# Subtracting the softmax maxima on TensorE in six of sixteen tiles of a Perceiver block

### What does this kernel compute?

```python
# cross attention, 16 heads of 8, causal: only the first 64 rows of the context count
q = layernorm(x) @ Wq + bq;  k, v = ctx @ Wk + bk, ctx @ Wv + bv
logits = where(causal, einsum("bqhd,bkhd->bhqk", q, k) / sqrt(8), -inf)
x = x + einsum("bhqk,bkhd->bqhd", softmax(logits), v) @ Wo + bo
# linear attention, 128 features per head
q, k, v = split(layernorm(x) @ W_qkv.T)
q_p, k_p = elu(q @ proj) + 1, elu(k @ proj) + 1
kv, z = einsum(k_p, v), 1 / (q_p . k_p.sum() + 1e-8)
x = x + (q_p @ kv * z) @ W_out.T + b_out
# feed-forward 128 -> 352 -> 128, every operand quantised blockwise to FP4 and back
h = silu(fp4(y) @ fp4(w_gate)) * (fp4(y) @ fp4(w_up))      # y = layernorm(x)
x = x + fp4(h) @ fp4(w_down)
```

### What was edited?

In tiles 5, 7, 9, 11, 13 and 15 `x_sub` is gone. ScalarE rounds the maxima to bf16 (`x_mhigh`), GpSimd takes what is left, also as bf16 (`x_mlow`), and TensorE adds both parts, multiplied by minus the identity, onto the scores in the bank (`x_shift`: four bf16 matmuls of 128 by 512). The exponential reads the bank and writes SBUF; the bank is held until it ends. `xmax` has two buffers instead of one. The static orders of all five engines are rewritten as well: the first lines of the order of TensorE are shown, those of the other engines are left out. The idle passes go from 72 to 62.

```diff
 
...
         kblk = sb("kblk", [P, 2, 2, HP, S])
-        xmax = sb("xmax", [P, H])
+        xmax = sb("xmax", [P, 2, H])
+        mhigh = sb("mhigh", [P, 2, H], BF16)
+        mlow = sb("mlow", [P, 2, H], BF16)
+        negb = sb("negb", [P, P], BF16)
         prob = sb("prob", [P, 2, H * S])
         probT = sb("probT", [P, 2, HP, P])
...
+            return sum(t in SHIFT for t in range(n))
+
         def feature(p, c):
             which, units, at = (FEATURES if p < LATE else FEATURES_LATE)[c]
...
-            f_store(1); l_place(7); f_store(2); f_store(3); f_store(4); f_store(5); f_store(6); f_store_last(14)
+            l_place(0); l_place(1); l_place(2); l_place(3); l_place(4); f_store(0); l_place(5); l_place(6)
+            f_store(1); f_store(2); l_place(7); f_store(3); f_store(4); f_store(5); f_store(6); f_store_last(14)
             f_store_last(15)
...
 
+            def x_mlow(t):
+                pool.wait_ge(sem["x_mhigh"], shifted(t) + 1)
+                pool.wait_ge(sem["x_shift"], shifted(t - 1))
+                pool.tensor_tensor(mlow[:, t % 2, :], xmax[:, t % 2, :], mhigh[:, t % 2, :], ALU.subtract).then_inc(
+                    sem["x_mlow"], 1)
+
             def l_res(p):
                 pool.wait_ge(sem["x_done"], p + 1)
...
                 if t == 0:
-                    pe.wait_ge(sem["mask_made"], 2)
+                    pe.wait_ge(sem["mask_made"], 3)
                 pe.wait_ge(sem["x_qT"], p + 1)
                 if t == 0:
                     pe.wait_ge(sem["x0_kblk"], 1)
                 pe.wait_ge(sem["x_kblk"], 2 * t + 1)
                 bank = scores(t)
-                take(("LF", 0) if t in SPARE else "XS", "x_sub", t + 1)
+                if t in SHIFT:
+                    take(("LF", 0) if t in SPARE else "XS", "x_p", t + 1)
+                else:
+                    take(("LF", 0) if t in SPARE else "XS", "x_sub", t + 1 - shifted(t))
                 for b in range(2):
                     for g in range(2):
                         pe.matmul(bank[half[b], 512 * g:512 * g + 512], identb[half[g], half[g]],
@@ -510,6 +529,18 @@
                                          qT[half[g], p % 2, P * s + S * b:P * s + S * b + S],
                                          kblk[half[g], s, b, :, :], start=False, stop=True, skip_group_check=True)
                 last.then_inc(sem["x_s_psum"], 1)
+
+            def x_shift(t):
+                n = shifted(t)
+                pe.wait_ge(sem["x_mhigh"], n + 1)
+                pe.wait_ge(sem["x_mlow"], n + 1)
+                bank = scores(t)
+                for part in (mhigh, mlow):
+                    for g in range(2):
+                        last = pe.matmul(bank[:, 512 * g:512 * g + 512], negb[:, :],
+                                         part[:, t % 2, HP * g:HP * g + HP].unsqueeze(2).to_broadcast([P, HP, S]),
+                                         start=False, stop=True, skip_group_check=True)
+                last.then_inc(sem["x_shift"], 1)
 
             def x_probT(t):
...
-            busy_first(8); x_k(0); x_v(0); x_k(1); x_inT(0); x_v(1); x_q(0); busy_first(2); x_scores(0)
-            x_scores(1); o_bias(); x_k(2); busy_first(2); x_k(3); busy_first(1); x_probT(0); x_inT(1)
...
+            busy_first(8); x_k(0); x_v(0); x_k(1); busy_first(1); x_inT(0); busy_first(2); x_q(0); busy_first(2)
+            x_scores(0); x_scores(1); x_k(2); busy_first(2); x_inT(1); busy_first(2); x_q(1); x_v(1); x_probT(0)
...
-                act.wait_ge(sem["x_sub"], t + 1)
-                act.activation(prob[:, t % 2, :], prob[:, t % 2, :], ACT.Exp, scale=SCALE).then_inc(sem["x_p"], 1)
+                if t in SHIFT:
+                    act.wait_ge(sem["x_shift"], shifted(t) + 1)
+                    if t > 1:
+                        act.wait_ge(sem["x_pT_psum"], t - 1)
+                    act.activation(prob[:, t % 2, :], scores(t), ACT.Exp, scale=SCALE).then_inc(sem["x_p"], 1)
+                else:
+                    act.wait_ge(sem["x_sub"], t + 1 - shifted(t))
+                    act.activation(prob[:, t % 2, :], prob[:, t % 2, :], ACT.Exp, scale=SCALE).then_inc(sem["x_p"], 1)
+
+            def x_mhigh(t):
+                act.wait_ge(sem["x_max"], t + 1)
+                act.wait_ge(sem["x_shift"], shifted(t - 1))
+                act.activation(mhigh[:, t % 2, :], xmax[:, t % 2, :], ACT.Copy).then_inc(sem["x_mhigh"], 1)
 
             def x_pT(t):
                 act.wait_ge(sem["x_pT_psum"], t + 1)
...
-                dve.wait_ge(sem["x_sub"], t)
-                dve.tensor_reduce(xmax[:, :], heads(scores(t)), AX, ALU.max).then_inc(sem["x_max"], 1)
+                if t > 1:
+
+                    if t - 2 in SHIFT:
+                        dve.wait_ge(sem["x_mlow"], shifted(t - 1))
+                    else:
+                        dve.wait_ge(sem["x_sub"], t - 1 - shifted(t - 1))
+                dve.tensor_reduce(xmax[:, t % 2, :], heads(scores(t)), AX, ALU.max).then_inc(sem["x_max"], 1)
 
             def x_sub(t):
                 dve.wait_ge(sem["x_max"], t + 1)
                 if t > 1:
                     dve.wait_ge(sem["x_pT_psum"], t - 1)
                 dve.tensor_tensor(heads(prob[:, t % 2, :]), heads(scores(t)),
-                                  xmax[:, :].unsqueeze(2).to_broadcast([P, H, S]), ALU.subtract).then_inc(
+                                  xmax[:, t % 2, :].unsqueeze(2).to_broadcast([P, H, S]), ALU.subtract).then_inc(
                     sem["x_sub"], 1)
 
             def x_ro(p):
...
                 dve.wait_ge(sem["k_loaded"], 16)
                 dve.tensor_copy(identb[:, :], ident).then_inc(sem["mask_made"], 1)
+                dve.tensor_scalar(negb[:, :], ident, -1.0, None, ALU.mult).then_inc(sem["mask_made"], 1)
                 dve.tensor_copy(maskb[:, :], con[:, CAUSAL:CAUSAL + S]).then_inc(sem["mask_made"], 1)
```

More of the change, by code:

```diff
@@ L63 @@
 EARLY = 2
+SHIFT = (5, 7, 9, 11, 13, 15)
 EVENTS = """
@@ L67 @@
 small_made mask_made ones_made zeroed bo_psum bo_made pst_high pst_made qw_steps fT_psum fT_ready
-x0_norm x_stats x_mv x_pre x_pow x_norm x_inT_psum x_inT x_q_psum x_k_psum x_qT x_kT x_v_psum x_v x_kblk x0_kblk x_s_psum x_max x_sub x_p
+x0_norm x_stats x_mv x_pre x_pow x_norm x_inT_psum x_inT x_q_psum x_k_psum x_qT x_kT x_v_psum x_v x_kblk x0_kblk x_s_psum x_max x_sub x_mhigh x_mlow x_shift x_p
 x_pT_psum x_pT x_o_psum x_ro x_on x_onT_psum x_onT x_out_psum x_res x_done
@@ L187, in scores, with shifted @@
             return LF[:, 0:1024] if t in SPARE else XS[:, :]
+        def shifted(n):
+            return sum(t in SHIFT for t in range(n))
         def feature(p, c):
@@ L429, in _ @@
[L429 to L442, removed]
+            x_rstd(0); x_kblk(0); x_rstd(1); x_kblk(1); x_norm(1); x_kblk(2); x_kblk(3); x_rstd(2); x_norm(2)
@@ new lines, in _ @@
+            x_kblk(4); x_rstd(3); x_kblk(5); x_res(0); x_norm(3); l_rstd(0); l_norm(0); x_kblk(6); x_res(1)
+            x_mlow(5); x_rstd(4); x_res(2); l_low(0); x_norm(4); x_kblk(7); x_rstd(5); l_rstd(1); x_res(3)
+            l_norm(1); w_round(); l_low(1); x_norm(5); x_kblk(8); x_mlow(7); x_rstd(6); w_back(); l_rstd(2)
+            l_norm(2); x_kblk(9); x_norm(6); x_mlow(9); x_kblk(10); l_res(0); x_res(4); l_low(2); l_rstd(3)
+            l_norm(3); f_rstd(0); f_norm(0); x_kblk(11); q_divide(0, "qx"); l_low(3); q_round(0, "qx")
@@ new lines, in _ @@
+            x_mlow(11); l_rstd(4); l_res(1); l_res(2); l_norm(4); x_rstd(7); x_norm(7); x_res(5); x_kblk(12)
+            x_kblk(13); l_low(4); q_divide(0, "qh"); l_res(3); q_round(0, "qh"); x_mlow(13); x_res(6); f_rstd(1)
+            q_divide(1, "qh"); f_norm(1); q_round(1, "qh"); q_divide(1, "qx"); x_kblk(14); l_rstd(5)
+            q_round(1, "qx"); l_norm(5); f_rstd(2); f_norm(2); l_low(5); x_kblk(15); l_rstd(6); l_norm(6)
+            q_divide(2, "qx"); x_mlow(15); q_divide(2, "qh"); q_round(2, "qx"); l_res(4); q_round(2, "qh")
@@ new lines, in _ @@
+            q_divide(3, "qh"); l_low(6); f_rstd(3); f_norm(3); q_round(3, "qh"); q_divide(4, "qh")
+            q_round(4, "qh"); q_divide(5, "qh"); q_divide(3, "qx"); q_round(5, "qh"); q_round(3, "qx"); x_res(7)
+            f_rstd(4); f_norm(4); l_rstd(7); l_norm(7); q_divide(4, "qx"); q_divide(6, "qh"); l_low(7); l_res(5)
+            q_round(4, "qx"); l_res(6); q_round(6, "qh"); q_divide(7, "qh"); f_rstd(5); f_norm(5)
+            q_round(7, "qh"); q_divide(5, "qx"); l_res(7); q_divide(8, "qh"); q_round(8, "qh"); q_round(5, "qx")
@@ L444, in _ @@
+            q_divide(9, "qh"); q_round(9, "qh"); f_rstd(6); f_norm(6); q_divide(6, "qx"); q_divide(10, "qh")
+            q_round(6, "qx"); q_divide(11, "qh"); q_round(10, "qh"); f_rstd(7); q_round(11, "qh")
+            q_divide(12, "qh"); q_round(12, "qh"); q_divide(13, "qh"); q_round(13, "qh"); q_divide(14, "qh")
+            q_round(14, "qh")
         @block.tensor
@@ L737, in _ @@
[L737 to L766, removed]
@@ new lines, in _ @@
```

(120 more changed lines are left out.)

86 lines of the change are left out of this document (removed).

### What did one profiled run look like?

How to read it: one execution, slowest core, us unless ns; L and a number is a source line. 1 busy time by engine, 2 the same in 40 slices (tenths; PEclk the granted TensorE clock), 3 DMA queues, 4 the chain that set the end, 5 groups by cost and what they waited for, 6 DMA issues and landing times.

```text
span 265.8 us, 8179 instructions
## 1 busy us (share of the span) xinstructions
PE 244.7 (92%) x3027; PEld 174.4 (66%) x3027; DVE 228.2 (86%) x449; ACT 180.5 (68%) x302; POOL 187.9 (71%) x292
## 2 busy tenths in 40 slices
PE   7969888999999999999999999999899899799694
PEld 3545556658679768877787667787667558565253
DVE  5899975499779898989888999998989989999583
ACT  2456548699989699788996678776777766630111
POOL 4895999955922775889487957874897783598450
PEclk9999999999999999999999999999999999999999
DMA  7910001302303000130402300310003100000000
GB/s 226 394 72 2 4 0 45 81 0 47 74 20 88 19 2 16 39 71 22 102 2 62 80 4 19 83 43 2 21 2 89 53 2 21 2 2 20 1 20 22
DMA packets 8567, 12.47 MB, mean 47 GB/s; under 512 B 1872, under 2 KB 4816, under 8 KB 8400
## 3 DMA queue, kind: packets, MB, share of 16 engines
q1 hardware_dynamic: 8240, 11.62, 16.1%
q10 hardware_dynamic: 288, 0.33, 0.5%
HBM read 4.60 MB, written 1.05 MB: 21 GB/s over the span
## 4 chain that ended last, share of the span: by engine, by line
PE 63%; DVE 16%; issue 9%; ACT 7%; POOL 3%; DMA 1%; DVEq 0%; POOLq 0%; ACTq 0%
PE LA L622 6%; PE XA L532 5%; PE LF L593 5%; PE XS L519 4%; PE LF L588 4%; PE LA L604 4%; PE FA L668 3%; PE XS L509 3%; PE LA L634 3%; PE FA L675 2%; PE FA L690 2%; PE LA L612 2%; PE XA L549 2%; PE FA L564 2%; PE XA L489 1%
## 5 line engine op out<-in xcount | busy, mean ns | idle before, releaser
L858 ACT ACTIVATE ebuf<-LF 128x1024 f32<-128x1024 f32 (+1 forms) x74 | 61.6, 842 | 6.9 <-PE LF L588 4.4
L1038 DVE SCALAR_TENSOR_TENSOR kp<-ebuf,LF 128x1024 f32<-128x1024 f32 (+1 forms) x38 | 36.9, 982 | 3.4 <-ACT ebuf L858 2.8
L1038 DVE SCALAR_TENSOR_TENSOR qp<-ebuf,LF 128x1024 f32<-128x1024 f32 (+1 forms) x36 | 35.0, 973 | 4.5 <-ACT ebuf L858 2.3
L335 POOL TENSOR_TENSOR kblk<-kT,con 128x512 f32<-128x512 f32 x31 | 33.1, 1091 | 4.4 <-PE XS L509 3.8
L588 PE MATMUL LF<-pst,st 128*128 128x512 f32 x60 | 24.7, 478 | 0.4 <-DVE kp L1038 0.4
L593 PE MATMUL LF<-st,pst 128*128 128x256 f32 x112 | 22.7, 316 | 0.8 <-DVE qp L1038 0.5
L709 PE MATMUL LF<-idle 128*128 128x512 bf16 x72 | 20.6, 407 | 1.0 <-POOL idle L415 1.0
L997 DVE TENSOR_REDUCE xmax<-XS 128x16 f32<-128x1024 f32 x13 | 15.7, 1209 | 6.7 <-PE XS L509 6.7
L385 POOL TENSOR_TENSOR hy<-hy,he 128x352 f32<-128x352 f32 x15 | 14.0, 932 | 8.5 <-DVE he L1095 8.5
L593 PEld LDWEIGHTS LF<-st,pst 128*128 128x128 f32 x112 | 16.0, 189 | 4.1 <-issue 2.4
L622 PE MATMUL LA<-qp,kv 128*32 128x128 f32 x512 | 17.3, 275 | 1.5 <-ACT loT L876 0.9
(11 more groups left out here) (202 smaller groups left out, 648.3 us busy)
## 6 DMA issues: line engine op xcount, KB each, us to landing
st<-high SPq DMA_DIRECT2D x64, 64.0 KB, 2.0
st<-low SPq DMA_DIRECT2D x32, 64.0 KB, 2.0
kp<-in_stacked SPq DMA_DIRECT2D x1, 1024.0 KB, 9.9
out<-xall SPq DMA_DIRECT2D x7, 128.0 KB, 1.8
xall<-in_x SPq DMA_DIRECT2D x1, 768.0 KB, 6.2
cT<-in_ctxT SPq DMA_DIRECT2D x1, 768.0 KB, 7.7
wcat<-in_ffn SPq DMA_DIRECT2D x1, 576.0 KB, 10.7
ws<-in_w SPq DMA_DIRECT2D x1, 384.0 KB, 4.0
```

Source lines behind the costliest of these rows:

```text
L335: pool.tensor_tensor(kblk[:, s, b, :, :], kT[:, p % 2, P * s + S * b:P * s + S * b + S].unsqueeze(1).to_broadcast([P, HP, S]), hm8.unsquee ...
L858: act.activation(e, banks, ACT.Exp, scale=1.0 / E).then_inc(sem["l_e"], 1)
L1038: dve.scalar_tensor_tensor(out=dst[:, 512 * units[0]:512 * units[0] + 512 * len(units)], in0=e, scalar=E, in1=banks, op0=ALU.min, op1=ALU. ...
```

### What were the times without the change?

| | |
|---|---|
| time, median of 3 runs | 268.16 us (267.53 to 269.61) |
| the profiled execution's own time | 267.6 us |
| its span | 265.8 us |
| TensorE (PE) busy, matmuls | 244.7 us, 92% x3027 |
| TensorE weight loads (PEld) | 174.4 us, 66% |
| VectorE (DVE) busy | 228.2 us, 86% x449 |
| ScalarE (ACT) busy | 180.5 us, 68% x302 |
| GpSimd (POOL) busy | 187.9 us, 71% x292 |
| the chain that ended last | TensorE 63%, VectorE 16%, issue 9%, ScalarE 7%, GpSimd 3% |

### What did the forecast say?

TensorE was taken to set the pace from 80 to 160 us, VectorE from 220 to 240 us. The sum was 268.2 + 3.7 for passes − 4 for VectorE's relief = 268 us, range 263.5 to 272.5 us.

### Did it help?

The kernel now needs 3.0% more time.

The changed kernel takes 276.01 us (275.38 to 276.18, 4 runs), the one before 268.75 us in its four runs: a ratio of 1.0302, with a 95% interval of 1.0267 to 1.0337 (the two medians by themselves give 1.027). It is slower by 7.3 us. Executions of one kernel differ in the mean clock granted to TensorE and with it in time (the kernel before: 266.7 us in a run at 1.000, 271.1 us in one at 0.981), so the ratios leave out executions over 1.5% above the fastest of their kernel, and a comparison at equal clock is given beside the medians where it matters.

What follows compares the result with a forecast made beforehand.

Steps and rivals of the forecast that it cites:

- The rewritten orders of all engines: Across the whole kernel, the new static orders of all engines could not be priced and were taken as zero.
- The price of the passes: On TensorE, 24 added matmuls cost 5.6 us; 3.7 us is paid in the full stretch, tiles 9, 11, 13, 15.
- VectorE gives back 4 of its 7.3 us: Six subtractions of 1.22 us leave VectorE, the later engine outside TensorE's full stretch; 4 of 7.3 us credited.
- The strongest way to slower: TensorE pays all 5.6 us, VectorE's relief becomes waits, odd tiles' bank held: 272 us; slower by over 1% given 0.32.

### Why was the prediction wrong?

The forecast was no change, 268.0 us with a range of 263.5 to 272.5 us; the kernel takes 276.0 us against 268.75 us, slower by 7.3 us.

**The main cause.** In the new order of GpSimd one normalisation of linear attention stands behind the masks of a tile and two other steps, and TensorE waits 4.03 us for it, from 44.8 to 48.8 us; its clock is then at half until about 54 us. With that normalisation and the small step that feeds it put ahead of the three, and nothing else changed, the kernel took 270.4 instead of 276.0 us, so this one wait with the clock behind it is 5.6 of the 7.3 us. In the kernel before, GpSimd finished the same normalisation at 50.1 us and TensorE took it at 52.7 us without a wait: it is the two rewritten orders that don't fit each other. With the waits left and the clock held by idle passes in this hole and in one near the end it took 272.9 us: the clock is 3.1 us in all. In that profile 2.0 us of it lie behind the first hole and 0.9 us at the end.

The span adds up so (by the last addition of linear attention, and the last of all): 5.7 us for the wait and its clock; then 1.8 us less than before, because the changed kernel is otherwise ahead at that point (236.5 against 238.3 us with the wait gone); then 4.6 us more behind it, of which 0.9 us is clock. 5.7 - 1.8 + 4.6 = 8.5 us, the difference of the spans.

- **The rewritten orders of all engines were taken as zero, as they could not be priced.** This is the step that failed. The order of GpSimd cost 5.6 us in the measured time by the placing of one normalisation; the order of the end cost another 4.6 us of the span. Putting some steps of the end back as they were, with more idle passes, won 1.2 us in the profile, 0.9 us of which the clock alone also gave (269.5 against 270.4 us in the medians, the same ratio within its interval). The other 3.4 us are feed-forward work of two tiles that is done only behind the last linear attention; putting that back was not tried. That they belong to the order is shown by two other kernels: this stretch takes 29.0 us in the new orders without the shift (the subtraction on TensorE), 26.0 us in the old orders with it, and 25.2 us in the kernel before.
- **The price of the passes, 24 of 0.233 us, 5.6 us, of which 3.7 us is paid.** The size was about right, 0.215 us each, 5.2 us, though the 0.233 us was read from float32 passes of another step. With the passes doubled the kernel with the early normalisation took 275.6 instead of 270.4 us, 3.4 to 4.3 us of it at equal clock; that is close to the 3.7 us that the sum took. In the old orders the price was full.
- **VectorE gives back 4 of its 7.3 us.** A fixed credit does not hold, as it depends on the order. In the new orders the same kernel without the shift took 281.4 us, 5.4 us more than with it, passes paid; in the orders of before the shift made the kernel slower, 275.8 against 268.0 us, with no credit to be seen. The four corners are 268.0 us (old orders, no shift), 275.8 (old, shift), 281.4 (new, none), 276.0 (new, shift). VectorE's busy time fell by 7.0 us in the old orders but by only 3.4 us in the changed kernel; why its other steps take longer there was not looked into.
- **Clock.** The sum had no term for it, as the kernel before holds the full clock in the profile. There the longest wait of TensorE is 1.68 us; the new order has one of 4.03 us and one of 1.85 us, and the clock fell behind both.
- **The strongest way to slower, 272 us,** named the passes at full price and the bank held longer. The time lay 4 us above it, and came another way: a normalisation late in GpSimd's queue, which is no step of the shift. Where the shift was put into the old orders, this rival did come true: no wait of 4 us, the passes at full price, 275.8 us.

What stays open: whether the shift can be made to pay against the old kernel. The best kernel here with the shift, with the early normalisation and some steps of the end put back, is still 0.7% behind (ratio 1.0066, 1.0031 to 1.0102).
